# Routing stage: source added by TensorE in PSUM, normalization on ScalarE, scale and bias as two wide VectorE operations, loads one batch further ahead

## Chip, cores and metric

One core of a Trainium2 chip. The metric is the device time of the program in microseconds (us); lower is better.

## The reference, cut to what matters

A chain of layers over 16 sequences of 512 tokens and 256 channels (float32). The change lies in the last layer, in the stage between its attention and its experts:

```python
attn = attn @ Wo + bo
x = _layer_norm(src + attn, ln1_g, ln1_b)       # over the 256 channels, EPS = 1e-05
keys = (x @ router_w + router_b)[..., 0]
expert_idx = jnp.remainder(jnp.floor(keys).astype(jnp.int32), N_EXPERTS)   # N_EXPERTS = 4
ff_out = jnp.zeros_like(x)
for e in range(N_EXPERTS):
    h = jax.nn.relu(x @ W1[e] + b1[e])
    y = h @ W2[e] + b2[e]
    ff_out = ff_out + jnp.where((expert_idx == e)[..., None], y, 0.0)
return _layer_norm(x + ff_out, ln2_g, ln2_b)
```

## The kernel before

The program runs its layers as stages, one after the other, each closed by a clean-up of its semaphores. The routing stage (`route_phase`) takes the sequences one by one as 16 batches of 512 tokens (J = 4 tiles of 128 tokens on the partitions, C = 256 channels in each). For each batch TensorE transposes the attention output into psA, ScalarE copies it to SBUF, and TensorE multiplies by Wo into psY; VectorE adds the source, takes mean and variance, normalizes with scale and bias, and computes the key and the expert of each token. TensorE then counts, with small matmuls, the place of each token in its expert's list, VectorE turns that into slots, and GpSimd scatters the rows (x1, the residual x, the gate and the token's number: 772 floats each) to DRAM. The buffers for rows, source and gate are double, that for the attention output is single; two batches are in flight, and each engine's program order is fixed by its `round_`. During the first four rounds of two batches the stage also loads the experts' weights (two loads of 1 MB per round). The expert stage starts when all rows are scattered.

The change also calls these helpers, which it leaves as they are:

```python
def over_tiles(ap):
    return ap.unsqueeze(1).to_broadcast([P, J, C])

def moments(self, nc, dve, tile, b):          # of class Norm
    for j in range(J):
        last = nc.vector.bn_stats(self.stats[:, j, :], tile(j))
    last.then_inc(self.stats_ready, 1)
    dve.wait_ge(self.stats_ready, b + 1)
    nc.vector.memset(self.pause[:], 0.0)
    for j in range(J):
        last = nc.vector.bn_aggr(self.mv[:, j, :], self.stats[:, j, :])
    last.then_inc(self.mv_ready, 1)

def rsqrt(self, nc, k, pool, b):              # of class Norm
    pool.wait_ge(self.mv_ready, b + 1)
    nc.gpsimd.tensor_tensor(self.ve[:], self.mv[:, :, 1], k.eps[:], ALU.add).then_inc(self.ve_ready, 1)
    pool.wait_ge(self.ve_ready, b + 1)
    nc.gpsimd.tensor_tensor(self.rstd[:], self.ve[:], k.minus_half[:], ALU.pow).then_inc(self.rstd_ready, 1)
```

Of the kernel before, what the change touches and what calls it, by code (L numbers as in the profile page):

```python
# [7 lines left out]
ACT = mybir.ActivationFunctionType  # L8
AX = mybir.AxisListType

P = 128
C = 256
CB = C // P
# [2069 lines left out]
def route_phase(nc, k, d):  # L2083


    with ExitStack() as ctx:
# [12 lines left out]
        att = sb("att", [P, J, C])  # L2099
# [3 lines left out]
        junk = sb("junk", [P, J, C])  # L2103
# [8 lines left out]
        pool_pause = sb("pool_pause", [P, 2])  # L2112
        nxt = k.next_row
        ln1 = Norm(nc, ctx, "rou_ln1")
        psA, psY = ps("psA", [P, CB, T]), ps("psY", [P, J, C])
        psR = ps("psR", [P, T])
        PREFIX, TOTAL = psR[:, 0:J * NE], psR[:, J * NE:(J + 1) * NE]
        weights, att_loaded, init = sem("weights"), sem("att_loaded"), sem("init")
# [4 lines left out]
        t_done, z1g_done, x1_done = sem("t_done"), sem("z1g_done"), sem("x1_done")  # L2123
# [8 lines left out]
        @block.sync  # L2132
        def _(sp):
            sp.dma_start(wo[:], d["Wo"].rearrange("(k p) n -> p k n", p=P)).then_inc(weights, 16)
            for n, ap in rowb.items():
                sp.dma_start(ap[:], d["rows"][ROWS.index(n)].partition_broadcast(P)).then_inc(weights, 16)
            for ap, n in ((before, "before"), (experts, "experts"), (ids, "ids")):
                sp.dma_start(ap[:], d[n]).then_inc(weights, 16)

            def load_attention(b):  # L2140
                sp.dma_start(att[:], k.att_dram[b]).then_inc(att_loaded, 16)

            def load_rows(b, p):
                sp.dma_start(gate[p][:], k.mrows_dram[3, b].partition_broadcast(P)).then_inc(gate_loaded[p], 16)

            def load_source(b, p):
                sp.dma_start(src[p][:], k.src_dram[b]).then_inc(src_loaded[p], 16)

            def step(b, p):
                sp.wait_ge(aT_ps, b + 2)  # L2150
                load_attention(b + 2)

                sp.wait_ge(t_done, b + 1)
                load_source(b + 2, p)
                sp.wait_ge(copied, b + 1)
                load_rows(b + 2, p)

            load_attention(0)
            for p in range(2):
                load_source(p, p)  # L2160
                load_rows(p, p)
            sp.wait_ge(aT_ps, 1)
            load_attention(1)
            with sp.Fori(0, NE) as i:
                for p in range(2):
                    step(2 * i + p, p)

                for w, n in ((k.moe_w1, "moe_W1"), (k.moe_w2, "moe_W2")):
                    sp.dma_start(w[:, bass.ds(i, 1)].rearrange("p o k f -> p (o k) f"),
                                 d[n][bass.ds(i, 1)].rearrange("o (k p) f -> p (o k) f", p=P)).then_inc(k.moe_loaded, 16)  # L2170
            with sp.Fori(NE, rounds - 1) as i:
                for p in range(2):
                    step(2 * i + p, p)

        @block.tensor
        def _(pe):
            def project_out(b):
                pe.wait_ge(att_loaded, 16 * b + 16)
                pe.wait_ge(aT_done, b)
                to_channels(nc, k, psA, att).then_inc(aT_ps, 1)  # L2180
                pe.wait_ge(aT_done, b + 1)
                pe.wait_ge(t_done, b)
                for j in range(J):
                    for cb in range(CB):
                        last = nc.tensor.matmul(psY[:, j, :], aT[:, cb, j * P:(j + 1) * P], wo[:, cb, :],
                                                start=(cb == 0), stop=(cb == CB - 1))
                last.then_inc(y_done, 1)

            def count(b):

                pe.wait_ge(member_done, b + 1)
                pe.wait_ge(slot_done, b)
                for j in range(J):
                    out = PREFIX[:, j * NE:(j + 1) * NE]
                    nc.tensor.matmul(out, before_bf[:], member[:, j, :], start=True, stop=(j == 0))
                    for earlier in range(j):
                        nc.tensor.matmul(out, ones_bf[:], member[:, earlier, :], start=False, stop=(earlier == j - 1))
                for j in range(J):
                    last = nc.tensor.matmul(TOTAL, ones_bf[:], member[:, j, :], start=(j == 0), stop=(j == J - 1))
                last.then_inc(ranks_done, 1)  # L2200

            pe.wait_ge(weights, 112)
            pe.wait_ge(init, 1)
            def round_(i, last=False):
                for p in range(2):
                    count(2 * i + p)
                    if not last:
                        project_out(2 * i + p + 2)

            project_out(0)  # L2210
            project_out(1)
            round_(0)
            with pe.Fori(1, rounds - 1) as i:
                round_(i)
            round_(rounds - 1, last=True)

        @block.scalar
        def _(act):
# [13 lines left out]
            def round_(i, last=False):  # L2232
                for p in range(2):
                    if not (last and p == 1):
                        fill_rows(2 * i + p + 1, i + p, 1 - p)
                    if not last:
                        copy_attention(2 * i + p + 2)

            copy_attention(0)
            fill_rows(0, 0, 0)  # L2240
            copy_attention(1)
            round_(0)
            with act.Fori(1, rounds - 1) as i:
                round_(i)
            round_(rounds - 1, last=True)

        @block.gpsimd
        def _(pool):
            def scatter(b, p):
                pool.wait_ge(slot_done, b + 1)  # L2250
                pool.wait_ge(copied, b + 1)

                nc.gpsimd.tensor_tensor(pool_pause[:, p:p + 1], k.eps[:, 0:1], k.eps[:, 0:1], ALU.add)
                for j in range(J):
                    nc.gpsimd.indirect_dma_start(k.rows_dram, bass.IndirectOffsetOnAxis(ap=slot_i[p][:, j:j + 1], axis=0),
                                                 rows[p][:, j, :], None).then_inc(scattered[p], 16)

            def round_(i, last=False):
                for p in range(2):
                    b = 2 * i + p  # L2260
                    if not (last and p == 1):
                        ln1.rsqrt(nc, k, pool, b + 1)
                    scatter(b, p)

            nc.gpsimd.memset(ones[:], 1.0)
# [4 lines left out]
            ln1.rsqrt(nc, k, pool, 0)  # L2270
# [3 lines left out]
            round_(rounds - 1, last=True)  # L2274
# [4 lines left out]
        def _(dve):  # L2279
            def add_source(b, i, p):  # L2280
                dve.wait_ge(y_done, b + 1)
                dve.wait_ge(src_loaded[p], 16 * (i + 1))
                nc.vector.tensor_tensor(z[p][:], psY[:], src[p][:], ALU.add).then_inc(t_done, 1)
                dve.wait_ge(t_done, b + 1)
                nc.vector.memset(ln1.pause[:], 0.0)
                ln1.moments(nc, dve, lambda j: z[p][:, j, :], b)

            def normalize(b, i, p):

                dve.wait_ge(ln1.rstd_ready, b + 1)  # L2290
                for j in range(J):
                    last = nc.vector.scalar_tensor_tensor(z[p][:, j, :], z[p][:, j, :], ln1.mv[:, j, 0:1],
                                                          rowb["l1_ln1_g"][:], ALU.subtract, ALU.mult)
                last.then_inc(z1g_done, 1)
                dve.wait_ge(z1g_done, b + 1)
# [4 lines left out]
                for j in range(J):  # L2300
                    last = nc.vector.scalar_tensor_tensor(rows[p][:, j, ROW_X1:ROW_X1 + C], z[p][:, j, :],
                                                          ln1.rstd[:, j:j + 1], rowb["l1_ln1_b"][:], ALU.mult, ALU.add)
                last.then_inc(x1_done, 1)

            def choose(b, p):
# [10 lines left out]
                for j in range(J):  # L2316
                    instruction = nc.vector.tensor_tensor_reduce(
                        out=junk[:, j, :], in0=rows[p][:, j, ROW_X1:ROW_X1 + C], in1=rowb["router_w"][:], scale=1.0,
# [39 lines left out]
            def round_(i, last=False):  # L2358
                for p in range(2):
                    b = 2 * i + p  # L2360
                    if not (last and p == 1):
                        add_source(b + 1, i + p, 1 - p)
                    place_rows(b, i, p)
                    if not (last and p == 1):
                        normalize(b + 1, i + p, 1 - p)
                        choose(b + 1, 1 - p)
# [7 lines left out]
            add_source(0, 0, 0)  # L2374
            normalize(0, 0, 0)
# [4 lines left out]
            round_(rounds - 1, last=True)  # L2380
# [425 lines left out]
```

## Time and profile before

| | before |
|---|---|
| median of 3 runs | 3810.72 us (3810.64 to 3813.1) |
| the profiled execution: time, span | 3807.45 us, 3805.7 us |
| busy over the span: PE, PEld, DVE | 88%, 48%, 65% |
| busy over the span: ACT, POOL | 41%, 35% |
| granted TensorE clock, mean of the span | 0.937 |
| routing: start of the first and the last add of the source | 3000.5 us, 3184.3 us |

PE is TensorE's matmuls, PEld its weight loads, DVE VectorE, ACT ScalarE, POOL GpSimd, SPq the queue of SyncE. Busy shares are averages over stages with different limits, so the routing stage is read from rows of its own stretch. Times in a row are busy microseconds, then the mean nanoseconds of one instruction, then the idle time just before them with what released it.

### The profile page before, as it was taken

The page shows a single profiled execution, that of the slowest core. Times are in us where ns is not written, and L with a number is a line of the kernel's source. Part 1 is how long each engine was busy: PE and PEld are TensorE (multiplying, and loading weights), DVE is VectorE, ACT ScalarE, POOL GpSimd, SP SyncE. Part 2 cuts the span into 40 slices and gives each one's busy share as a digit, 9 for nine tenths or more (in the row PEclk, how much of TensorE's full clock was granted, in tenths as well). Part 3 has the DMA queues.
Part 4 walks back from the last instruction along what each step waited for, and adds up shares of the span by engine and source line. Part 5 has one row for each costly group of instructions (what it writes and reads, how often), then busy time and mean ns, then how long its engine had stood idle before and what let it go on. Part 6 is the DMA issues. An engine that isn't in the chain of part 4 may idle for free. (4 is left out here: it accounts for less than half of the span.)

```text
span 3805.7 us, 60997 instructions
## 1 busy us (share of the span) xinstructions
PE 3337.3 (88%) x17120; PEld 1829.8 (48%) x17121; DVE 2464.3 (65%) x5968; ACT 1569.3 (41%) x2157; POOL 1326.7 (35%) x1701
## 2 busy tenths in 40 slices
PE   4999997999968999997898799999999653999998
PEld 3666664765634444443665133333233342666665
DVE  3455664667867877873565688888887475444444
ACT  0333232544525555554343266666666421111111
POOL 1354454436753333332565200000000144344444
PEclk7999998999979999998999699999999776999999
DMA  2000000003473333331455622222221475122221
GB/s 86 21 14 21 21 15 11 10 20 106 144 179 90 101 105 110 105 103 59 143 206 189 125 86 86 74 83 82 81 81 51 145 285 206 62 66 62 65 65 46
DMA packets 252824, 343.56 MB, mean 90 GB/s; under 512 B 36258, under 2 KB 214546, under 8 KB 252562
## 3 DMA queue, kind: packets, MB, share of 16 engines
q1 hardware_dynamic: 239826, 302.06, 25.7%
q0 software_dynamic: 9024, 36.86, 2.5%
q10 hardware_dynamic: 3840, 3.15, 0.6%
q8 instruction: 48, 0.79, 0.1%
q14 instruction: 86, 0.70, 0.1%
HBM read 211.66 MB, written 129.74 MB: 90 GB/s over the span
## 5 line engine op out<-in xcount | busy, mean ns | idle before, releaser
L1680 DVE TENSOR_REDUCE full_mx<-full_psS 128x1 f32<-128x512 f32 x1024 | 649.9, 685 | 86.4 <-PE full_psS L1538 68.9
L1636 ACT ACTIVATE full_pT<-full_psT 128x1024 f32<-128x1024 f32 x512 | 497.1, 1021 | 241.6 <-PE full_psT L1560 238.7
L1240 ACT ACTIVATE causal_pT<-causal_psT 128x1024 f32<-128x1024 f32 (+3 forms) x512 | 334.4, 705 | 230.4 <-PE causal_psT L1168 229.7
L1538 PE MATMUL full_psS<-full_ks,full_qs 96*128 96x512 bf16 x1024 | 366.0, 403 | 33.3 <-DMA full_ks<-parts_dram 20.2
L1348 POOL TENSOR_SCALAR_AFFINE_SELECT causal_pT<-causal_pT 128x256 f32<-128x256 f32 x512 | 205.9, 409 | 407.6 <-ACT causal_pT L1240 403.7
L1291 DVE TENSOR_REDUCE causal_mx<-causal_psS 128x1 f32<-128x384 f32 (+1 forms) x512 | 305.9, 620 | 38.2 <-PE causal_psS L1150 34.2
L1146 PE MATMUL causal_psS<-causal_ks,causal_qs 96*128 96x128 bf16 (+3 forms) x1024 | 283.2, 315 | 39.0 <-DMA causal_ks<-parts_dram 19.8
L1560 PE MATMUL full_psT<-full_qs,full_ks 98*128 98x512 bf16 x1024 | 308.9, 387 | 8.4 <-issue 4.8
L1726 POOL TENSOR_TENSOR full_vp<-full_vd,full_one 128x1024 f32<-128x1024 f32 x16 | 30.3, 1894 | 745.7 <-DMA full_vd<-v_dram 745.7
L1577 PE MATMUL full_psO<-full_pT,full_vp 128*32 128x512 f32 x2048 | 276.5, 612 | 0.2
L1538 PEld LDWEIGHTS full_psS<-full_ks,full_qs 96*128 96x128 bf16 x1024 | 95.3, 98 | 353.9 <-DVE full_mx L1680 250.3
L2581 PE MATMUL exp_psY<-moe_w,exp_hidT 128*128 x1088 | 248.9, 382 | 1.9 <-ACT exp_hidT L2618 1.2
L2565 PE MATMUL exp_psH<-moe_w,exp_x1T 128*128 x544 | 247.2, 598 | 1.8 <-ACT exp_x1T L2613 1.8
L1168 PE MATMUL causal_psT<-causal_qs,causal_ks 98*128 98x512 bf16 (+3 forms) x1024 | 216.8, 304 | 16.1 <-ACT causal_pT L1240 10.1
L434 PE MATMUL ret_psY<-ret_w,ret_gT 128*128 128x256 f32 x1024 | 226.4, 379 | 0.8 <-ACT ret_gT L495 0.8
L424 PE MATMUL ret_psF<-ret_h1T,ret_w 128*128 128x512 f32 x512 | 226.9, 597 | 0.0
L2581 PEld LDWEIGHTS exp_psY<-moe_w,exp_hidT 128*128 128x128 f32 x1088 | 201.3, 190 | 30.8 <-issue 4.8
L1146 PEld LDWEIGHTS causal_psS<-causal_ks,causal_qs 96*128 96x128 bf16 x1024 | 97.6, 99 | 237.2 <-DVE causal_mx L1291 97.3
L434 PEld LDWEIGHTS ret_psY<-ret_w,ret_gT 128*128 128x128 f32 x1024 | 192.1, 190 | 26.6 <-ACT ret_gT L495 1.6
L1287 DVE CUSTOM_DVE_ANT_0 causal_psS<-causal_psS,causal_row_mask 128x128 f32<-128x128 f32 (+1 forms) x512 | 176.1, 374 | 32.3 <-PE causal_psS L1146 27.8
L1181 PE MATMUL causal_psO<-causal_pT,causal_vp 128*32 128x512 f32 (+3 forms) x2048 | 191.3, 445 | 3.6 <-POOL causal_pT L1348 3.0
L2618 ACT ACTIVATE exp_hidT<-exp_psT 128x1024 f32<-128x1024 f32 x68 | 69.6, 1024 | 276.8 <-PE exp_psT L2574 276.8
(265 smaller groups left out, 5880.4 us busy)
## 6 DMA issues: line engine op xcount, KB each, us to landing
exp_rt<-rows_dram SPq DMA_DIRECT2D x68, 386.0 KB, 3.0
parts_dram<-rot_parts SPq DMA_DIRECT2D x16, 1536.0 KB, 6.0
causal_qs<-parts_dram SPq DMA_DIRECT2D x384, 64.0 KB, 2.2
parts_dram<-mid_parts SPq DMA_DIRECT2D x16, 1536.0 KB, 6.0
full_qs<-parts_dram SPq DMA_DIRECT2D x384, 64.0 KB, 2.2
causal_ks<-parts_dram SPq DMA_DIRECT2D x360, 64.0 KB, 2.2
full_ks<-parts_dram SPq DMA_DIRECT2D x360, 64.0 KB, 2.2
x_res<-in_x SPq DMA_DIRECT2D x16, 512.0 KB, 4.1
```

The source lines that it names most:

```text
L424: last = nc.tensor.matmul(psF[:, f % 2, :], w1[:, cb, f * P:(f + 1) * P], h1T[:, cb, :], start=(cb == 0), stop=(cb == CB - 1))
L434: last = nc.tensor.matmul(psY[:, j, :], gT[:, f, j * P:(j + 1) * P], w2[:, f, :], start=(f == 0), stop=(f == FB - 1))
L1146: last = nc.tensor.matmul(out, qs[p][0:KS, h, qt * P:(qt + 1) * P], ks[p][0:KS, h, 0:seen(qt)], start=True, stop=qt < MASKED_BY_DVE)
L1240: nc.scalar.activation(pT[:, u % 2, 2 * pr:2 * pr + 2, first_q(kt):T], psT[:, pr, :, first_q(kt):T], ACT.Exp, scale=HD ** -0.5).then_inc(e ...
L1291: nc.vector.reduce_max(mx[:, qt, h:h + 1], scores, axis=AX.X).then_inc(max_done, 1)
L1538: last = nc.tensor.matmul(out, qs[p][0:KS, h, qt * P:(qt + 1) * P], ks[p][0:KS, h, 0:seen(qt)], start=True, stop=not causal)
L1560: last = nc.tensor.matmul(psT[:, pr, n, first_q(kt):T], ks[p][0:KX, h, kt * P:(kt + 1) * P], qs[p][0:KX, h, first_q(kt):T], start=True, st ...
L1577: last = nc.tensor.matmul(psO[VW * n:VW * (n + 1), first_q(kt):T], vp[p][:, kt, G4 * g + n, :], pT[:, u % 2, n, first_q(kt):T], start=(kt ...
L1636: nc.scalar.activation(pT[:, u % 2, 2 * pr:2 * pr + 2, first_q(kt):T], psT[:, pr, :, first_q(kt):T], ACT.Exp, scale=HD ** -0.5).then_inc(e ...
L1680: nc.vector.reduce_max(mx[:, qt, h:h + 1], psS[:, bank(b - 1, False, ("S", n)), 0:seen(qt)], axis=AX.X).then_inc(max_done, 1)
L2565: last = nc.tensor.matmul(psH[:, n, :], x1T[p][:, cb, :], w1[:, bass.ds(e, 1), cb, n * T:(n + 1) * T].rearrange("p o f -> p (o f)"), start ...
L2581: last = nc.tensor.matmul(psY[:], hidT[:, f, :], w2[:, bass.ds(e, 1), f, :].rearrange("p o f -> p (o f)"), start=(f == 0), stop=(f == FB - 1))
```

## The change

The source enters psY as a matmul with the identity, ahead of the projection, in the same accumulation; psY becomes double. VectorE takes the moments from psY, two batches ahead of the batch that it places. GpSimd computes the shift (minus the mean, times the reciprocal root) beside the reciprocal root. ScalarE reads psY and writes (y * rstd + shift) to z, and VectorE multiplies by the scale and adds the bias, each as one operation over 1024 elements per partition. The attention buffer becomes double, with a semaphore for each half, and loads, transposes and projection run one batch further ahead; `junk` is gone, and the product for the key is written to z.

```diff
--- before.py
+++ after.py
@@ -2096,11 +2096,10 @@
 
         gate = [sb(f"gate{i}", [P, C]) for i in range(2)]
         src = [sb(f"src{i}", [P, J, C]) for i in range(2)]
-        att = sb("att", [P, J, C])
+        att = [sb(f"att{i}", [P, J, C]) for i in range(2)]
         aT = sb("aT", [P, CB, T])
         z = [sb(f"z{i}", [P, J, C]) for i in range(2)]
         rows = [sb(f"rows_out{i}", [P, J, ROW]) for i in range(2)]
-        junk = sb("junk", [P, J, C])
         key, key_f, above = sb("key", [P, J]), sb("key_f", [P, J]), sb("above", [P, J])
         key_i, expert_i, expert_f = sb("key_i", [P, J], I32), sb("expert_i", [P, J], I32), sb("expert_f", [P, J])
 
@@ -2109,18 +2108,21 @@
         place = sb("place", [P, J, NE])
         slot = sb("slot", [P, J])
         slot_i = [sb(f"slot_i{i}", [P, J], I32) for i in range(2)]
-        pool_pause = sb("pool_pause", [P, 2])
+        pool_pause = sb("pool_pause", [P, 4])
         nxt = k.next_row
         ln1 = Norm(nc, ctx, "rou_ln1")
-        psA, psY = ps("psA", [P, CB, T]), ps("psY", [P, J, C])
+        minus_one, minus_mean, shift = sb("minus_one", [P, J]), sb("minus_mean", [P, J]), sb("shift", [P, J])
+        psA, psY = ps("psA", [P, CB, T]), [ps(f"psY{i}", [P, J, C]) for i in range(2)]
         psR = ps("psR", [P, T])
         PREFIX, TOTAL = psR[:, 0:J * NE], psR[:, J * NE:(J + 1) * NE]
-        weights, att_loaded, init = sem("weights"), sem("att_loaded"), sem("init")
+        weights, init = sem("weights"), sem("init")
+        att_loaded = [sem(f"att_loaded{i}") for i in range(2)]
         gate_loaded = [sem(f"gate_loaded{i}") for i in range(2)]
         src_loaded = [sem(f"src_loaded{i}") for i in range(2)]
         scattered = [sem(f"scattered{i}") for i in range(2)]
         aT_ps, aT_done, y_done = sem("aT_ps"), sem("aT_done"), sem("y_done")
-        t_done, z1g_done, x1_done = sem("t_done"), sem("z1g_done"), sem("x1_done")
+        mean_done, shift_done = sem("mean_done"), sem("shift_done")
+        z_done, z1g_done, x1_done = sem("z_done"), sem("z1g_done"), sem("x1_done")
         copied, member_done = sem("copied"), sem("member_done")
         key_step, slot_step = sem("key_step"), sem("slot_step")
         ranks_done, slot_done = sem("ranks_done"), sem("slot_done")
@@ -2137,53 +2139,66 @@
             for ap, n in ((before, "before"), (experts, "experts"), (ids, "ids")):
                 sp.dma_start(ap[:], d[n]).then_inc(weights, 16)
 
-            def load_attention(b):
-                sp.dma_start(att[:], k.att_dram[b]).then_inc(att_loaded, 16)
-
-            def load_rows(b, p):
+            def load_attention(b, p):
+                if not (isinstance(b, int) and b < 2):
+                    sp.wait_ge(aT_ps, b - 1)
+                sp.dma_start(att[p][:], k.att_dram[b]).then_inc(att_loaded[p], 16)
+
+            def load_source(b, p):
+                if not (isinstance(b, int) and b < 2):
+                    sp.wait_ge(y_done, b - 1)
+                sp.dma_start(src[p][:], k.src_dram[b]).then_inc(src_loaded[p], 16)
+
+            def load_gate(b, p):
+                if not (isinstance(b, int) and b < 2):
+                    sp.wait_ge(copied, b - 1)
                 sp.dma_start(gate[p][:], k.mrows_dram[3, b].partition_broadcast(P)).then_inc(gate_loaded[p], 16)
 
-            def load_source(b, p):
-                sp.dma_start(src[p][:], k.src_dram[b]).then_inc(src_loaded[p], 16)
-
-            def step(b, p):
-                sp.wait_ge(aT_ps, b + 2)
-                load_attention(b + 2)
-
-                sp.wait_ge(t_done, b + 1)
-                load_source(b + 2, p)
-                sp.wait_ge(copied, b + 1)
-                load_rows(b + 2, p)
-
-            load_attention(0)
+            def round_(i):
+                for p in range(2):
+                    b = 2 * i + p
+                    load_attention(b + 4, p)
+                    load_source(b + 3, 1 - p)
+                    load_gate(b + 2, p)
+
             for p in range(2):
+                load_attention(p, p)
                 load_source(p, p)
-                load_rows(p, p)
-            sp.wait_ge(aT_ps, 1)
-            load_attention(1)
+                load_gate(p, p)
+            load_attention(2, 0)
+            load_source(2, 0)
+            load_attention(3, 1)
             with sp.Fori(0, NE) as i:
-                for p in range(2):
-                    step(2 * i + p, p)
+                round_(i)
 
                 for w, n in ((k.moe_w1, "moe_W1"), (k.moe_w2, "moe_W2")):
                     sp.dma_start(w[:, bass.ds(i, 1)].rearrange("p o k f -> p (o k) f"),
                                  d[n][bass.ds(i, 1)].rearrange("o (k p) f -> p (o k) f", p=P)).then_inc(k.moe_loaded, 16)
-            with sp.Fori(NE, rounds - 1) as i:
-                for p in range(2):
-                    step(2 * i + p, p)
+            with sp.Fori(NE, rounds - 2) as i:
+                round_(i)
+            load_source(B - 1, 1)
+            load_gate(B - 2, 0)
+            load_gate(B - 1, 1)
 
         @block.tensor
         def _(pe):
-            def project_out(b):
-                pe.wait_ge(att_loaded, 16 * b + 16)
+            def project_out(b, i, p):
+                pe.wait_ge(att_loaded[p], 16 * (i + 1))
                 pe.wait_ge(aT_done, b)
-                to_channels(nc, k, psA, att).then_inc(aT_ps, 1)
+                to_channels(nc, k, psA, att[p]).then_inc(aT_ps, 1)
+                pe.wait_ge(src_loaded[p], 16 * (i + 1))
+                if not (isinstance(b, int) and b < 2):
+                    pe.wait_ge(z_done, b - 1)
+                first_of_bank = range(0, J, 2)
+                for j in first_of_bank:
+                    nc.tensor.matmul(psY[p][:, j, :], k.ident[:], src[p][:, j, :], start=True, stop=False)
                 pe.wait_ge(aT_done, b + 1)
-                pe.wait_ge(t_done, b)
                 for j in range(J):
+                    if j not in first_of_bank:
+                        nc.tensor.matmul(psY[p][:, j, :], k.ident[:], src[p][:, j, :], start=True, stop=False)
                     for cb in range(CB):
-                        last = nc.tensor.matmul(psY[:, j, :], aT[:, cb, j * P:(j + 1) * P], wo[:, cb, :],
-                                                start=(cb == 0), stop=(cb == CB - 1))
+                        last = nc.tensor.matmul(psY[p][:, j, :], aT[:, cb, j * P:(j + 1) * P], wo[:, cb, :],
+                                                start=False, stop=(cb == CB - 1))
                 last.then_inc(y_done, 1)
 
             def count(b):
@@ -2201,18 +2216,21 @@
 
             pe.wait_ge(weights, 112)
             pe.wait_ge(init, 1)
-            def round_(i, last=False):
+
+            def round_(i, rest=B):
                 for p in range(2):
                     count(2 * i + p)
-                    if not last:
-                        project_out(2 * i + p + 2)
-
-            project_out(0)
-            project_out(1)
+                    if rest - p > 3:
+                        project_out(2 * i + p + 3, i + 1 + p, 1 - p)
+
+            project_out(0, 0, 0)
+            project_out(1, 0, 1)
+            project_out(2, 1, 0)
             round_(0)
-            with pe.Fori(1, rounds - 1) as i:
+            with pe.Fori(1, rounds - 2) as i:
                 round_(i)
-            round_(rounds - 1, last=True)
+            round_(rounds - 2, rest=4)
+            round_(rounds - 1, rest=2)
 
         @block.scalar
         def _(act):
@@ -2229,78 +2247,95 @@
                 nc.scalar.activation(rows[p][:, :, ROW_X:ROW_X + C], k.x[:, bass.ds(b * J, J), :], ACT.Copy
                                      ).then_inc(copied, 1)
 
-            def round_(i, last=False):
+            def normalize(b, p):
+                act.wait_ge(shift_done, b + 1)
+                if not (isinstance(b, int) and b < 2):
+                    act.wait_ge(member_done, b - 1)
+                for j in range(J):
+                    last = nc.scalar.activation(z[p][:, j, :], psY[p][:, j, :], ACT.Identity,
+                                                scale=ln1.rstd[:, j:j + 1], bias=shift[:, j:j + 1])
+                last.then_inc(z_done, 1)
+
+            def round_(i, rest=B):
                 for p in range(2):
-                    if not (last and p == 1):
-                        fill_rows(2 * i + p + 1, i + p, 1 - p)
-                    if not last:
-                        copy_attention(2 * i + p + 2)
+                    b = 2 * i + p
+                    left = rest - p
+                    if left > 3:
+                        copy_attention(b + 3)
+                    if left > 2:
+                        normalize(b + 2, p)
+                    if left > 1:
+                        fill_rows(b + 1, i + p, 1 - p)
 
             copy_attention(0)
+            copy_attention(1)
+            normalize(0, 0)
+            copy_attention(2)
+            normalize(1, 1)
             fill_rows(0, 0, 0)
-            copy_attention(1)
             round_(0)
-            with act.Fori(1, rounds - 1) as i:
+            with act.Fori(1, rounds - 2) as i:
                 round_(i)
-            round_(rounds - 1, last=True)
+            round_(rounds - 2, rest=4)
+            round_(rounds - 1, rest=2)
 
         @block.gpsimd
         def _(pool):
-            def scatter(b, p):
+            def scatter(b, p, spare):
                 pool.wait_ge(slot_done, b + 1)
                 pool.wait_ge(copied, b + 1)
 
-                nc.gpsimd.tensor_tensor(pool_pause[:, p:p + 1], k.eps[:, 0:1], k.eps[:, 0:1], ALU.add)
+                nc.gpsimd.tensor_tensor(pool_pause[:, spare:spare + 1], k.eps[:, 0:1], k.eps[:, 0:1], ALU.add)
                 for j in range(J):
                     nc.gpsimd.indirect_dma_start(k.rows_dram, bass.IndirectOffsetOnAxis(ap=slot_i[p][:, j:j + 1], axis=0),
                                                  rows[p][:, j, :], None).then_inc(scattered[p], 16)
 
-            def round_(i, last=False):
+            def scale_and_shift(b):
+                ln1.rsqrt(nc, k, pool, b)
+                nc.gpsimd.tensor_tensor(minus_mean[:], ln1.mv[:, :, 0], minus_one[:], ALU.mult).then_inc(mean_done, 1)
+                pool.wait_ge(mean_done, b + 1)
+                pool.wait_ge(ln1.rstd_ready, b + 1)
+                nc.gpsimd.tensor_tensor(shift[:], minus_mean[:], ln1.rstd[:], ALU.mult).then_inc(shift_done, 1)
+
+            def round_(i, rest=B):
                 for p in range(2):
-                    b = 2 * i + p
-                    if not (last and p == 1):
-                        ln1.rsqrt(nc, k, pool, b + 1)
-                    scatter(b, p)
-
+                    if rest - p > 2:
+                        scale_and_shift(2 * i + p + 2)
+                    scatter(2 * i + p, p, p if rest > 2 else 2 + p)
+
+            nc.gpsimd.memset(minus_one[:], -1.0)
             nc.gpsimd.memset(ones[:], 1.0)
             for p in range(2):
                 last = nc.gpsimd.memset(rows[p][:, :, ROW_ID:ROW], 0.0)
             last.then_inc(init, 1)
             pool.wait_ge(init, 1)
-            ln1.rsqrt(nc, k, pool, 0)
+            scale_and_shift(0)
+            scale_and_shift(1)
             round_(0)
             with pool.Fori(1, rounds - 1) as i:
                 round_(i)
-            round_(rounds - 1, last=True)
+            round_(rounds - 1, rest=2)
             for p in range(2):
                 pool.wait_ge(scattered[p], 64 * rounds)
 
         @block.vector
         def _(dve):
-            def add_source(b, i, p):
+            def moments(b, p):
                 dve.wait_ge(y_done, b + 1)
-                dve.wait_ge(src_loaded[p], 16 * (i + 1))
-                nc.vector.tensor_tensor(z[p][:], psY[:], src[p][:], ALU.add).then_inc(t_done, 1)
-                dve.wait_ge(t_done, b + 1)
-                nc.vector.memset(ln1.pause[:], 0.0)
-                ln1.moments(nc, dve, lambda j: z[p][:, j, :], b)
-
-            def normalize(b, i, p):
-
-                dve.wait_ge(ln1.rstd_ready, b + 1)
-                for j in range(J):
-                    last = nc.vector.scalar_tensor_tensor(z[p][:, j, :], z[p][:, j, :], ln1.mv[:, j, 0:1],
-                                                          rowb["l1_ln1_g"][:], ALU.subtract, ALU.mult)
-                last.then_inc(z1g_done, 1)
-                dve.wait_ge(z1g_done, b + 1)
+                dve.wait_ge(z_done, b)
+                ln1.moments(nc, dve, lambda j: psY[p][:, j, :], b)
+
+            def scale(b, i, p):
+
+                dve.wait_ge(z_done, b + 1)
+                nc.vector.tensor_tensor(z[p][:], z[p][:], over_tiles(rowb["l1_ln1_g"][:]), ALU.mult).then_inc(z1g_done, 1)
                 if not (isinstance(i, int) and i == 0):
                     dve.wait_ge(scattered[p], 64 * i)
                 nc.vector.tensor_copy(rows[p][:, :, ROW_ID:ROW_ID + 1].bitcast(I32),
                                       ids[:, bass.ds(b * J, J)].unsqueeze(2))
-                for j in range(J):
-                    last = nc.vector.scalar_tensor_tensor(rows[p][:, j, ROW_X1:ROW_X1 + C], z[p][:, j, :],
-                                                          ln1.rstd[:, j:j + 1], rowb["l1_ln1_b"][:], ALU.mult, ALU.add)
-                last.then_inc(x1_done, 1)
+                dve.wait_ge(z1g_done, b + 1)
+                nc.vector.tensor_tensor(rows[p][:, :, ROW_X1:ROW_X1 + C], z[p][:], over_tiles(rowb["l1_ln1_b"][:]),
+                                        ALU.add).then_inc(x1_done, 1)
 
             def choose(b, p):
 
@@ -2315,7 +2350,7 @@
                 dve.wait_ge(x1_done, b + 1)
                 for j in range(J):
                     instruction = nc.vector.tensor_tensor_reduce(
-                        out=junk[:, j, :], in0=rows[p][:, j, ROW_X1:ROW_X1 + C], in1=rowb["router_w"][:], scale=1.0,
+                        out=z[p][:, j, :], in0=rows[p][:, j, ROW_X1:ROW_X1 + C], in1=rowb["router_w"][:], scale=1.0,
                         scalar=k.cols[:, COLS["router_b"][0]:COLS["router_b"][0] + 1], op0=ALU.mult, op1=ALU.add,
                         accum_out=key[:, j:j + 1])
                 follow(instruction)
@@ -2355,14 +2390,15 @@
                 nc.vector.memset(ln1.pause[:], 0.0)
                 assert taken[0] == SLOT_STEPS
 
-            def round_(i, last=False):
+            def round_(i, rest=B):
                 for p in range(2):
                     b = 2 * i + p
-                    if not (last and p == 1):
-                        add_source(b + 1, i + p, 1 - p)
+                    left = rest - p
+                    if left > 2:
+                        moments(b + 2, p)
                     place_rows(b, i, p)
-                    if not (last and p == 1):
-                        normalize(b + 1, i + p, 1 - p)
+                    if left > 1:
+                        scale(b + 1, i + p, 1 - p)
                         choose(b + 1, 1 - p)
 
             dve.wait_ge(weights, 112)
@@ -2371,13 +2407,14 @@
             nc.vector.tensor_copy(before_bf[:], before[:])
 
             nc.vector.tensor_scalar(nxt[:], experts[:], float(k.CAP), None, ALU.mult)
-            add_source(0, 0, 0)
-            normalize(0, 0, 0)
+            moments(0, 0)
+            moments(1, 1)
+            scale(0, 0, 0)
             choose(0, 0)
             round_(0)
             with dve.Fori(1, rounds - 1) as i:
                 round_(i)
-            round_(rounds - 1, last=True)
+            round_(rounds - 1, rest=2)
 
 
 def expert_phase(nc, k, d, out):
```

## Rows read from the trace of the kernel before

**Rows 1.** View of line L2283: durations (min/median/max), first and last start, its idle time.

```profile
L2283 DVE TENSOR_TENSOR rou_z<-rou_psY,rou_src x16: 1216/1224/1225, 3000.5 to 3184.3; 128x1024 f32<-128x1024 f32 x16
...
  PE rou_psY L2185: 22.5, 5
```

**Rows 2.** Groups of instructions by line and shape: count | busy us, mean ns | idle before.

```profile
L2185 PE MATMUL rou_psY<-rou_wo,rou_aT 128*128 128x256 f32 x256 | 84.9, 503 | 48.8 <-ACT rou_aT L2222 48.8
...
L693 ACT ACTIVATE mix_z<-x_res,mix_shift,mix_ln_rstd 128x256 f32 x52 | 26.9, 592 | 0.0
L2292 DVE SCALAR_TENSOR_TENSOR rou_z<-rou_z,rou_ln_mv,rou_rowb_l_ln_g 128x256 f32<-128x256 f32 x64 | 26.8, 480 | 8.9 <-POOL rou_ln_rstd L186 8.9
L2301 DVE SCALAR_TENSOR_TENSOR rou_rows_out<-rou_z,rou_ln_rstd,rou_rowb_l_ln_b 128x256 f32<-128x256 f32 x64 | 26.7, 479 | 0.0
...
L2228 ACT ACTIVATE rou_rows_out<-rou_gate 128x1024 f32<-128x1024 f32 x16 | 16.9, 1056 | 131.9 <-DMA rows_dram<-rou_rows_out,rou_slot_i 131.9
```

**Rows 3.** Busy us by stretch: PE, PEld, DVE, ACT, POOL; granted clock, DMA share, GB/s.

```profile
3050.00:3100.00 50.00, 26.55 (x138) 21.10 (x136) 39.20 (x162) 11.66 (x12) 22.24 (x28) 0.73 0.81 292
```

## The prediction

> The routing stage takes 16 batches; the add of the source starts at 3000.5 us for the first and 3184.3 us for the last, 12.25 us per batch [rows 1]. VectorE sets that pace: it was busy 39.20 of 50 us in the stretch shown [rows 3], and waited only 22.5 us for the projection [rows 1]. ScalarE's long waits are for the scatter of the rows [rows 2]; they hide behind VectorE until the copy for the projection, queued behind them, comes late.
>
> Removed from VectorE per batch: the 1.22 us add [rows 1] and four plus four narrow operations, (26.8 + 26.7) / 16 = 3.3 us [rows 2]. Added: two wide ones, which I estimate by the wide add at 1.2 us each [rows 1]. Net 2.2 us, and some 0.6 us more because VectorE no longer stops for the reciprocal root (8.9 / 16) [rows 2]. ScalarE gains four activations at up to 0.59 us [rows 2], which fit into its waits. TensorE gains four matmuls beside eight, which are recorded as sixteen instructions and take 84.9 / 16 = 5.3 us [rows 2], so some 2.7 us; it was busy 26.55 of 50 us [rows 3], so there is room, and the deeper loads take the 22.5 us mostly away.
>
> Not all arrives. The engines of the DMA were 0.81 busy while weights also loaded [rows 3], which allows little under 10 to 11 us per batch in the first half; in the second half the scatter, whose buffer must be free again two batches later, should hold the batch near 9.5 us. Sum: 8 x 11 + 8 x 9.5 = 164 us for 16 batches, against 196; less a few microseconds of a longer start, about 27 us saved.
>
> The strongest way to the other side: TensorE keeps its granted clock of 0.73 [rows 3], its eight further instructions land in series with ScalarE's copy, whose queue now also holds the normalization behind the scatter, and a batch takes 13 us: 3822 us.
>
> I predict 3784 us, 8 in 10 between 3772 and 3798. Chances: faster by over 0.2% 0.9, within 0.2% 0.06, slower by over 0.2% 0.04.

## The result and the profile after

The changed kernel takes 3790.12 us (median of 4 runs, 3787.1 to 3792.66), the kernel before 3811.91 us beside it: ratio 0.9941, 95% interval 0.9924 to 0.9958. That is 21.8 us less.

The routing stage, from its first load (Wo) to the first load of the expert stage, took 226.7 us before (2984.11 to 3210.83 us) and 208.1 us after (2981.72 to 3189.82 us), 18.6 us less; the two profiled executions differ by 18.8 us (3807.45 and 3788.62 us). A batch's pace is read from the cast of its slots: the first is at 3015.31 us before and 3014.41 us after, the last at 3196.89 us and 3175.99 us. The 15 intervals take 181.6 us before and 161.6 us after. They fall into two parts: eight intervals in which the experts' weights also load, and seven without. Busy time of the changed kernel by stretch follows (columns as in the rows of before: PE, PEld, DVE, ACT, POOL, then granted clock, DMA share, GB/s), first the stretch that was shown of before [rows 3], then these two parts:

```profile
3050.00:3100.00 50.00, 37.20 (x204) 30.28 (x204) 34.45 (x139) 21.92 (x34) 31.12 (x42) 0.83 0.94 338
...
3014.41:3107.35 92.94, 63.12 (x364) 51.42 (x364) 64.19 (x264) 38.77 (x57) 54.54 (x73) 0.81 0.91 326
3107.35:3175.99 68.64, 38.97 (x250) 32.10 (x250) 52.55 (x213) 29.75 (x43) 46.77 (x58) 0.77 0.67 228
```

VectorE fell from 39.20 to 34.45 us of 50 while TensorE rose from 26.55 to 37.20 us and the DMA engines from 0.81 to 0.94 [rows 3]. Beside the weights a batch takes 92.9 / 8 = 11.6 us (before 13.0 us), without them 68.6 / 7 = 9.8 us (before 11.1 us). The groups by line and shape, where those of before are [rows 2] and the add of [rows 1]:

```profile
L2200 PE MATMUL rou_psY<-rou_wo,rou_aT 128*128 128x256 f32 x256 | 68.5, 403 | 3.0 <-ACT rou_aT L2240 3.0
...
L2255 ACT ACTIVATE rou_z<-rou_psY,rou_shift,rou_ln_rstd 128x256 f32<-128x256 f32 x64 | 30.9, 563 | 38.1 <-POOL rou_shift L2298 38.1
...
L2194 PE MATMUL rou_psY<-rou_src,ident_sb 128*128 128x256 f32 x64 | 22.4, 485 | 6.3 <-DMA rou_src<-src_dram 6.1
...
L2198 PE MATMUL rou_psY<-rou_src,ident_sb 128*128 128x256 f32 x64 | 20.5, 404 | 0.0
L2337 DVE TENSOR_TENSOR rou_rows_out<-rou_z,rou_rowb_l_ln_b 128x1024 f32<-128x1024 f32 x16 | 19.6, 1224 | 0.0
L2331 DVE TENSOR_TENSOR rou_z<-rou_z,rou_rowb_l_ln_g 128x1024 f32<-128x1024 f32 x16 | 19.5, 1219 | 0.6
...
L2246 ACT ACTIVATE rou_rows_out<-rou_gate 128x1024 f32<-128x1024 f32 x16 | 17.0, 1062 | 12.0 <-DMA rows_dram<-rou_rows_out,rou_slot_i 12.0
...
L2295 POOL TENSOR_TENSOR rou_minus_mean<-rou_ln_mv,rou_minus_one 128x4 f32<-128x4 f32 x16 | 10.6, 662 | 0.0
L2298 POOL TENSOR_TENSOR rou_shift<-rou_minus_mean,rou_ln_rstd 128x4 f32<-128x4 f32 x16 | 8.2, 512 | 1.3
```

The add (19.6 us) and the narrow operations (53.5 us) are gone from VectorE and two wide ones (39.1 us) have come: 34 us less. The projection's wait for the copy fell from 48.8 to 3.0 us. VectorE's waits in the stage show where the 34 us became 20 (181.6 to 161.6 us) (who waited, for whom: us in total, times, longest):

```profile
DVE rou_rows_out L2334 <- DMA rows_dram<-rou_rows_out,rou_slot_i: 25.5, 10, 6.9
DVE rou_ln_stats L172 <- PE rou_psY L2200: 22.6, 6, 9.4
```

VectorE waits 25.5 us for a row buffer that the scatter still reads, 17.5 us of it beside the weights and 8.0 us after them; before it was 0.8 us. Its wait for psY is 22.6 us in sum as before [rows 1], but 14.1 us of it now falls in the first two batches and 8.4 us in four later ones. So part of the time is now the return of the row buffer, where before it was VectorE's own work and a late psY.

### The profile page after: what moved, and what is told of

The parts are those of the page before. It is cut to its first block and busy times, and to the rows that moved or that the text cites. A ratio compares the mean times of both kernels' runs of the same rounds, so it can differ in the third digit from the quotient of the medians.

```text
span 3786.7 us, 61224 instructions
## 1 busy us (share of the span) xinstructions
PE 3345.4 (88%) x17248; PEld 1840.9 (49%) x17249; DVE 2431.1 (64%) x5840; ACT 1600.2 (42%) x2221; POOL 1348.9 (36%) x1734
## 5 line engine op out<-in xcount | busy, mean ns | idle before, releaser
L424 PE MATMUL ret_psF<-ret_h1T,ret_w 128*128 128x512 f32 x512 | 226.7, 596 | 0.0
L2655 ACT ACTIVATE exp_hidT<-exp_psT 128x1024 f32<-128x1024 f32 x68 | 69.6, 1024 | 277.7 <-PE exp_psT L2611 277.7
```

The costliest lines, as they stand in the source:

```text
L424: last = nc.tensor.matmul(psF[:, f % 2, :], w1[:, cb, f * P:(f + 1) * P], h1T[:, cb, :], start=(cb == 0), stop=(cb == CB - 1))
```

## Why every second interval was long before

Beside the weights, the intervals before were 11.2, 15.4, 11.2, 15.0, 11.2, 13.7, 11.2 and 15.2 us. Each of the four intervals of 13.7 us and more holds one wait of VectorE for psY. Three of them are these (start, duration, instruction, idle time before it):

```profile
3038.14 1.22 DVE L2283 TENSOR_TENSOR rou_z<-rou_psY,rou_src 128x1024 f32<-128x1024 f32 x1 [3.37 <-PE rou_psY L2185]
...
3064.32 1.22 DVE L2283 TENSOR_TENSOR rou_z<-rou_psY,rou_src 128x1024 f32<-128x1024 f32 x1 [3.56 <-PE rou_psY L2185]
...
3089.20 1.23 DVE L2283 TENSOR_TENSOR rou_z<-rou_psY,rou_src 128x1024 f32<-128x1024 f32 x1 [2.27 <-PE rou_psY L2185]
```

With the fourth, 3.80 us at 3115.61 us, they are 13.0 of the 22.5 us [rows 1]; the other 9.6 us is the wait for the first batch. The timeline shows what leads to the fourth:

```profile
3106.28 1.06 ACT L2228 ACTIVATE rou_rows_out<-rou_gate 128x1024 f32<-128x1024 f32 x1 [13.62 <-DMA rows_dram<-rou_rows_out,rou_slot_i]
...
3108.19 1.00 ACT L2222 ACTIVATE rou_aT<-rou_psA 128x1024 f32<-128x1024 f32 x1
3109.24 6.23 PE L2185 MATMUL rou_psY<-rou_wo,rou_aT 128*128 128x256 f32 x16 [6.42 <-ACT rou_aT L2222]
...
3115.61 1.22 DVE L2283 TENSOR_TENSOR rou_z<-rou_psY,rou_src 128x1024 f32<-128x1024 f32 x1 [3.80 <-PE rou_psY L2185]
```

ScalarE stood 13.62 us in front of the rows' filling, waiting for a scatter. The attention copy, behind the two filling copies in its order, could have started when the transposes ended near 3102.8 us. The projection began late and took 6.23 us (3.72 us at its quickest in this stage), and VectorE waited for it.

## Experiments

Two theories for what paid: (1) VectorE's lighter work; (2) order and depth, that is, the copy no longer behind the scatter wait. All kernels are timed beside the kernel before on the same chip: 3811.08 us for the first four, 3809.07 us for the last two.

### depth_only: the pipelining alone

```diff
-        att = sb("att", [P, J, C])
+        att = [sb(f"att{i}", [P, J, C]) for i in range(2)]
-        psA, psY = ps("psA", [P, CB, T]), ps("psY", [P, J, C])
+        psA, psY = ps("psA", [P, CB, T]), [ps(f"psY{i}", [P, J, C]) for i in range(2)]
...
-                        fill_rows(2 * i + p + 1, i + p, 1 - p)
-                    if not last:
-                        copy_attention(2 * i + p + 2)
+                    if left > 3:
+                        copy_attention(b + 3)
+                    if left > 1:
+                        fill_rows(b + 1, i + p, 1 - p)
...
-                        project_out(2 * i + p + 2)
+                        project_out(2 * i + p + 3, i + 1 + p, 1 - p)
```

> The kernel before, with only the pipelining of the change: two attention buffers, two psY, loads, transposes, copy and projection one batch further ahead, and the copy ahead of the rows' filling in ScalarE's order. VectorE's work is that of before, 11.3 us per batch. Theory 1 (VectorE's lighter work is what paid): VectorE waited only 22.5 us for the projection in all, mostly in the start, so at most 5 us come off and the kernel takes 3806 us or more. Theory 2 (order and depth paid): before, the scheduled slots of the weight-loading half came 13.0 us apart, every second one 15 us, since the attention copy stood behind the wait for the scatter; with the copy ahead of it all come 11.3 to 11.5 us apart, and 12 to 16 us come off: 3796 to 3800 us, most of what the whole change gave.

Measured: 3797.61 us, ratio 0.9967 (0.9954 to 0.9979): 13.5 us less. The two parts in its trace:

```profile
3016.40:3110.30 93.90, 57.90 (x302) 45.34 (x301) 80.47 (x328) 23.16 (x24) 44.46 (x57) 0.76 0.92 324
3110.30:3187.81 77.51, 37.03 (x210) 28.59 (x208) 67.41 (x276) 17.56 (x18) 38.22 (x48) 0.68 0.54 205
```

and of the kernel before:

```profile
3015.31:3119.40 104.09, 57.09 (x311) 45.68 (x312) 80.51 (x329) 23.43 (x24) 44.66 (x57) 0.72 0.81 296
3119.40:3196.89 77.49, 41.42 (x229) 32.25 (x227) 67.40 (x276) 16.58 (x17) 38.23 (x48) 0.71 0.56 214
```

VectorE's busy time is the same to 0.1 us. All 10.2 us come off beside the weights (104.1 to 93.9 us), none after (77.5 us in both); with a start longer by 1.8 us, the whole stage took 218.3 us, 8.5 us less. VectorE waits for psY only once, 12.1 us for the first batch: the 13.0 us in the long intervals are gone. The intervals are now 11.2 to 12.4 us, ScalarE's wait in front of the filling fell from 131.9 to 36.9 us, and a wait that is left no longer delays a copy:

```profile
3095.86 1.02 ACT L2231 ACTIVATE rou_aT<-rou_psA 128x1024 f32<-128x1024 f32 x1 [6.82 <-PE rou_psA L201]
3096.93 3.72 PE L2191 MATMUL rou_psY<-rou_wo,rou_aT 128*128 128x256 f32 x16 [1.11 <-ACT rou_aT L2231]
...
3101.11 1.06 ACT L2237 ACTIVATE rou_rows_out<-rou_gate 128x1024 f32<-128x1024 f32 x1 [4.23 <-DMA rows_dram<-rou_rows_out,rou_slot_i]
```

Theory 2 holds for this part, and theory 1's bound of 5 us is broken: it took VectorE's 22.5 us for a wait mostly in the start, where only 9.6 us of it lies. The run bundles the copy's place in the order with the second buffers; which of them would do alone wasn't tried.

### depth_and_source: the source on TensorE added to it

```diff
+                first_of_bank = range(0, J, 2)
+                for j in first_of_bank:
+                    nc.tensor.matmul(psY[p][:, j, :], k.ident[:], src[p][:, j, :], start=True, stop=False)
...
-                nc.vector.tensor_tensor(z[p][:], psY[p][:], src[p][:], ALU.add).then_inc(t_done, 1)
...
-                ln1.moments(nc, dve, lambda j: z[p][:, j, :], b)
+                ln1.moments(nc, dve, lambda j: psY[p][:, j, :], b)
```

> The same as depth_only, and the source enters psY by TensorE's identity matmul; VectorE loses its wide add, 1.24 us per batch, reads psY for moments and normalization, and still normalizes itself in two times four narrow operations, one batch ahead. Theory 1: it lies 15 to 20 us below depth_only (16 times 1.24 us). Theory 2: the slots are then near 10 us apart where the data paths allow, but the weight-loading half stays at 11 to 11.6 us; it lies 6 to 10 us below depth_only, near 3790 us, and the last step of the change (normalization on ScalarE, moments two batches ahead) adds under 4 us.

Measured: 3790.22 us, ratio 0.9944 (0.9924 to 0.9963), 7.4 us below depth_only and the same as the whole change. (The source's loads also run one batch further ahead here; in depth_only they don't.) Its four runs took 3779.91 to 3793.08 us, depth_only's six 3792.87 to 3803.27 us.

```profile
3019.80:3108.50 88.70, 67.88 (x370) 55.88 (x368) 70.52 (x312) 24.42 (x25) 43.22 (x56) 0.83 0.94 341
3108.50:3178.55 70.05, 41.60 (x250) 34.68 (x250) 60.09 (x265) 18.38 (x19) 38.02 (x48) 0.76 0.62 224
```

Here VectorE's work does pay where it is the limit: 7.5 us without the weights (77.5 to 70.0 us, seven intervals), 5.2 us beside them. The medians and the stages do not divide the gain alike:

| kernel | its median below that of the kernel before | routing stage, in its one trace |
|---|---|---|
| before | | 226.7 us |
| depth_only | 13.5 us | 218.3 us |
| depth_and_source | 20.9 us | 204.0 us |
| whole change | 21.8 us | 208.1 us |

By the medians the pipelining gave 13.5 us and the source 7.4 us (theory 2's 6 to 10 us); by the stages it was 8.5 and 14.3 us (near theory 1's 15 to 20 us). Both steps pay in both measures. Which is the larger isn't settled, since the ratios' intervals overlap (0.9954 to 0.9979 and 0.9924 to 0.9963) and each stage is one trace.

The last step, normalization on ScalarE, takes VectorE's busy time in the second part from 60.09 to 52.55 us, but the part only from 70.0 to 68.6 us, and the first part grows from 88.7 to 92.9 us. The waits show a likely reason:

```profile
ACT rou_rows_out L2246 <- DMA rows_dram<-rou_rows_out,rou_slot_i: 25.8, 10, 6.8
...
DVE rou_rows_out L2316 <- DMA rows_dram<-rou_rows_out,rou_slot_i: 5.9, 4, 2.2
```

VectorE's wait for the row buffer is 5.9 us here and 25.5 us after the last step, 19.6 us more, while ScalarE's falls from 25.8 to 12.0 us. The last step takes 6.3 and 7.5 us of busy time off VectorE in the two parts, so that wait is enough to take its saving back.

### few_weights and four_row_buffers: what holds the changed kernel

few_weights loads only expert 0's weights in the stage and uses them for all rows:

```diff
-            with sp.Fori(0, NE) as i:
+            with sp.Fori(0, 1) as i:
```

> The changed kernel, with the weight loads of experts 1 to 3 left out of the routing stage (2 MB are loaded there where it was 8 MB) and the weights of expert 0 used for all rows. If the rest of the forecast gain is lost because the DMA engines are shared with the weights, the first eight slots come 9.5 to 10 us apart where they were 11.6 us, and 12 to 15 us more come off: near 3776 us. If it is lost to the time from one scatter to the next use of its buffer whatever else is moved, the slots stay within 0.7 us of 11.6 us and the kernel within 6 us of the changed one's 3790 us.

Measured: 3781.04 us, ratio 0.9923 (0.9907 to 0.9940), 9.1 us below the changed kernel. The routing stage took 203.2 us, 4.9 us less; from there to the end it took 591.7 us, where all kernels that leave the expert stage alone took 594.4 to 596.9 us. This edit also changes which weights the expert stage reads.

```profile
3019.19:3107.10 87.91, 62.74 (x369) 51.87 (x370) 63.70 (x265) 39.26 (x57) 56.07 (x73) 0.84 0.79 273
3107.10:3174.57 67.47, 36.71 (x246) 30.43 (x244) 52.69 (x213) 29.16 (x42) 47.05 (x58) 0.78 0.66 232
```

The first part falls from 92.9 to 87.9 us, 11.0 us per batch, between the two expectations; VectorE still waits 22.5 us for row buffers. The shared transfers are some of it: 0.6 us per batch of the 1.8 us by which these batches are longer than those without weights.

four_row_buffers has four buffers for the rows and the slots; each expert's weights go into the same place, and the last ones are used for all rows:

```diff
-        rows = [sb(f"rows_out{i}", [P, J, ROW]) for i in range(2)]
+        rows = [sb(f"rows_out{i}", [P, J, ROW]) for i in range(4)]
...
-        slot_i = [sb(f"slot_i{i}", [P, J], I32) for i in range(2)]
+        slot_i = [sb(f"slot_i{i}", [P, J], I32) for i in range(4)]
```

> The changed kernel with four row buffers and slot lists where there were two; to make room, the weights of the four experts are loaded one after the other into the place of one, all 8 MB of them, and the last of them is used for all rows. If the wait for a row buffer (25.5 us on VectorE, 12.0 us on ScalarE in the changed kernel) is what holds the batches back, both waits vanish, the slots come 8.5 to 9.5 us apart after the weights and under 11 us beside them, and 12 to 20 us more come off: 3770 to 3778 us. If the transfers themselves are the limit, the wait moves to the loads or to the scatter and less than 5 us come off.

Measured: 3775.22 us, ratio 0.9914 (0.9898 to 0.9931), 14.9 us below the changed kernel. Of that the routing stage gives 9.6 us (198.5 where it was 208.1 us); from there to the end, where this edit changes the weights too, it took 589.9 us where it was 596.9 us. No engine waits for a row buffer any more, and

```profile
3016.61:3111.80 95.19, 60.87 (x370) 49.39 (x371) 63.05 (x265) 39.03 (x57) 57.28 (x73) 0.82 0.89 317
3111.80:3168.17 56.37, 34.72 (x246) 28.49 (x244) 51.69 (x214) 28.93 (x42) 47.77 (x58) 0.83 0.74 273
```

the part without weights falls from 68.6 to 56.4 us, 8.1 us per batch, with VectorE busy 51.69 us of it: there the buffer was what held the batch. Beside the weights nothing is gained (95.2 against 92.9 us). Its intervals are 8.3, 8.3, 22.0, 8.6, 8.3, 8.3, 22.5 and 8.9 us, and its wait has moved to the loads:

```profile
DVE rou_ln_stats L172 <- PE rou_psY L2206: 42.2, 4, 14.1
...
PE rou_psY L2200 <- DMA rou_src<-src_dram: 25.5, 4, 12.5
```

My expectation of under 11 us there was wrong. Without most of the weights a wait for the row buffer is left, and without the wait for the row buffer one for the loads: two limits seem to lie one behind the other in that part. A kernel without both wasn't run.

### no_shift and late_scatter: does the ScalarE step cost through the scatter's start?

The timeline of the changed kernel after one cast of the slots:

```profile
3118.52 0.17 DVE L2388 CAST rou_slot_i<-rou_slot 128x4 int32<-128x4 f32 x1
3118.73 1.22 DVE L2331 TENSOR_TENSOR rou_z<-rou_z,rou_rowb_l_ln_g 128x1024 f32<-128x1024 f32 x1
...
3119.30 0.71 POOL L2295 TENSOR_TENSOR rou_minus_mean<-rou_ln_mv,rou_minus_one 128x4 f32<-128x4 f32 x1
...
3119.99 1.23 DVE L2337 TENSOR_TENSOR rou_rows_out<-rou_z,rou_rowb_l_ln_b 128x1024 f32<-128x1024 f32 x1
3120.09 1.18 POOL L2298 TENSOR_TENSOR rou_shift<-rou_minus_mean,rou_ln_rstd 128x4 f32<-128x4 f32 x1
3121.23 0.19 POOL L2288 TENSOR_TENSOR rou_pool_pause<-eps 128x1 f32<-128x1 f32 x1
...
3121.59 1.06 POOL L2290 DMA_INDIRECT rows_dram<-rou_rows_out,rou_slot_i  x1 [0.17 <-issue]
```

The scatter starts 3.1 us after the cast here, and 2.3 to 3.1 us after it in the first fourteen batches of this kernel; in those of depth_and_source it is 0.6 to 1.0 us (3129.52 to 3130.16 us in one). In no_shift GpSimd leaves out L2295 and L2298, and ScalarE adds zero:

```diff
-                nc.gpsimd.tensor_tensor(minus_mean[:], ln1.mv[:, :, 0], minus_one[:], ALU.mult).then_inc(mean_done, 1)
-                pool.wait_ge(mean_done, b + 1)
-                pool.wait_ge(ln1.rstd_ready, b + 1)
-                nc.gpsimd.tensor_tensor(shift[:], minus_mean[:], ln1.rstd[:], ALU.mult).then_inc(shift_done, 1)
```

> The changed kernel without the two small GpSimd operations that form the shift (minus mean, times the reciprocal root), ahead of each scatter; ScalarE adds zero in their place, so the mean is not subtracted. Theory A: normalization on ScalarE gave nothing in the sum because its preparation on GpSimd starts each scatter later (2.4 us from the slots' cast to the first scatter, where it is 0.6 us with VectorE's normalization) and the row buffer comes back later. Then the scatter starts about 1.2 us earlier after the cast, VectorE's wait for a row buffer falls from 25.5 us to under 17 us, and the routing stage shrinks from 208.1 us by 4 to 10 us. Theory B: the wait is set by transfers alone and by VectorE running ahead into it; then wait and stage stay within 3 us of 25.5 us and 208.1 us.

Measured: 3787.20 us, ratio 0.9944 (0.9931 to 0.9956). The stage took 204.5 us, 3.6 us less, and VectorE's wait for a row buffer 19.3 us; both just miss theory A's bounds, and theory B's too. The scatter started 1.65 us after the cast (3062.71 to 3064.36 us in one batch), only 0.8 us earlier than the 2.4 us assumed, since the next GpSimd operation, 0.19 us elsewhere, now took 0.80 us beside VectorE's wide one. The edit also lets ScalarE's normalization start earlier, so its 3.6 us aren't the scatter's alone.

late_scatter changes only the scatter's start: it puts two operations of GpSimd into depth_and_source ahead of each scatter but the last:

```diff
                         ln1.rsqrt(nc, k, pool, b + 1)
+                        nc.gpsimd.tensor_tensor(idle_a[:], k.eps[:], k.minus_half[:], ALU.pow).then_inc(idled, 1)
+                        pool.wait_ge(idled, 2 * b + 1)
+                        nc.gpsimd.tensor_tensor(idle_b[:], idle_a[:], k.eps[:], ALU.mult).then_inc(idled, 1)
+                        pool.wait_ge(idled, 2 * b + 2)
```

> depth_and_source with two idle GpSimd operations (a power and a product of 4 elements per partition, some 1.3 us) ahead of each scatter, and nothing else. Theory A: each scatter starts some 1.3 us later after the slots' cast (0.6 us in depth_and_source), VectorE's and ScalarE's waits for a row buffer grow from 5.9 and 25.8 us, and the routing stage grows from 204.0 us by 4 to 12 us. Theory B: the stage stays within 3 us of 204.0 us, since the batch is set by VectorE's own 10.2 us and the scatter has room.

Measured: 3789.81 us, ratio 0.9953 (0.9940 to 0.9966). The scatter started 2.0 us after the cast on average, where it was 0.75 us in depth_and_source. Its stage took 209.5 us where depth_and_source's took 204.0 us, and the waits grew from 5.9 and 25.8 us:

```profile
ACT rou_rows_out L2247 <- DMA rows_dram<-rou_rows_out,rou_slot_i: 34.1, 10, 7.5
...
DVE rou_rows_out L2321 <- DMA rows_dram<-rou_rows_out,rou_slot_i: 11.1, 4, 3.1
```

Both traces lean to theory A, by 3.6 and 5.5 us of stage. The timed ratios don't separate either kernel from its partner (0.9944 and 0.9941; 0.9953 and 0.9944, with intervals of 0.0025 and more). So a later scatter is a likely part of what the ScalarE step lost, and its share stays open.

## Why the prediction was right

**The outcome.** I forecast 3784 us (3772 to 3798), 27 us saved, with the rest of VectorE's relief lost to the DMA and to the row buffer. Measured were 3790.12 us and 21.8 us saved. The total lay in the range; its path was right in part.

**The main cause.** Two parts of the change pay, and both are shown. The first is pipelining. With two attention buffers, two psY, work one batch further ahead and the attention copy ahead of the rows' filling, but VectorE's work unchanged, the kernel took 3797.61 us (ratio 0.9967, 0.9954 to 0.9979, 13.5 us less). Before, ScalarE stood up to 14.6 us in front of the filling, waiting for the scatter, with the copy for the projection behind it. Every second batch while the experts' weights loaded then came 13.7 to 15.4 us after the last one; with the pipelining none came later than 12.4 us. Whether the copy's place in the order would do without the second buffers wasn't tried. The second is the source in TensorE's accumulation, which takes a 1.22 us add per batch off VectorE: with it added, and the source loaded one batch further ahead, the kernel took 3790.22 us, 7.4 us less (runs of 3779.91 to 3793.08 us against 3792.87 to 3803.27 us). By the medians the pipelining is two thirds of the gain; by the length of the routing stage, in one trace each, it is 8.5 us against 14.3 us for the source, so their shares stay open. The third part, normalization on ScalarE with two wide VectorE operations, added nothing that can be measured: 3790.12 us with it.

**VectorE sets the pace, and loses net 2.2 us per batch.** The sizes were right: the wide operations took 1.22 us each, and VectorE lost 34 us of work in 16 batches. But VectorE alone set the pace only in the second half of the stage, without weights (11.1 us per batch). While the weights loaded, the late copy set every second batch. The prediction named that wait in one clause and gave it no term of its own; it lumped both halves into 12.25 us per batch. Of the work taken off VectorE, the part that went to ScalarE brought nothing.

**The deeper loads take VectorE's 22.5 us of waiting for the projection mostly away.** This held for one part of the wait and failed for the other. Before, 9.6 us of it fell in the first batch and 13.0 us in the four long batches. With the pipelining alone the 13.0 us were gone and 12.1 us were left in the first batch. In the whole change VectorE waited 22.6 us again, 14.1 us in the first two batches and 8.4 us in four later ones.

**TensorE has room.** Right: the source's matmuls took 42.9 / 16 = 2.7 us per batch, as forecast. From 3050 to 3100 us TensorE's busy time rose from 26.55 to 37.20 us and its granted clock from 0.73 to 0.83. The slower case, 13 us per batch at the clock of before, did not come.

**The DMA in the first half, 10 to 11 us per batch (the sum took 11).** It came out at 11.6 us, a term 5 us too small over eight batches. With only a quarter of the weights loaded it was 11.0 us, with four row buffers and all the weights 11.9 us: transfers and buffer seem to limit each other there, and neither alone accounts for it.

**The row buffer in the second half, near 9.5 us.** Near, at 9.8 us; the prediction gave 9.5 us without a working, so the closeness of the figure is in part luck. The cause is shown: with four row buffers in place of two these batches took 8.1 us, and VectorE's wait for a row buffer (8.0 us in this half, 25.5 us in the whole stage) was gone. That kernel took 3775.22 us, 14.9 us below the changed one, but only 9.6 us of it in the routing stage; it also reads other weights in the expert stage.

**Open.** How much of the ScalarE step's loss comes from the scatter starting later. Two small GpSimd operations fewer ahead of each scatter made the stage 3.6 us shorter; two more made it 5.5 us longer in a kernel without the ScalarE step. Each is one trace, and the timed medians don't separate them.

## What to carry to other kernels

An engine's wait for a far-away buffer also delays whatever stands behind it in that engine's order. Here the copy that feeds the next projection, moved ahead of such a wait together with second buffers, gave 13.5 us without moving any arithmetic: look for this first. When work is taken off the busiest engine, compute the next loop it will run into (here the scatter of a double buffer, 9.8 us per batch), since that gives the gain, not the microseconds removed. Split a stage where other traffic starts or stops, and add up each part by itself; do the same with a wait's total, which here hid 13.0 us inside the loop behind 9.6 us at its start.

## What the runs showed of the hardware

A GpSimd operation of four elements per partition, 0.20 us alone, took up to 1.18 us beside a wide VectorE tensor_tensor. In one batch of the changed kernel the two that form the shift (L2295 and L2298) ended at 3120.01 us and 3121.27 us, each 0.05 to 0.06 us after the VectorE operation beside it (3119.95 and 3121.22 us), while VectorE's kept its 1.22 us. The Trainium skill (SBUF — State Buffer, "Who interferes with whom") states that a VectorE instruction with two inputs in SBUF contends with a GpSimd instruction that reads SBUF, and that the order of issue decides which of the two is blocked. By that rule, the trace agrees where GpSimd's operation is the later one. The other way round it shows no delay: the wide operation at 3118.73 us began while GpSimd's power (3118.27 us, 1.04 us long) was under way, and still took 1.22 us. The two small operations of the shift, on the way to the scatter, cost (10.6 + 8.2) / 16 = 1.2 us per batch, where two at 0.20 us would be 0.4 us.

Four indirect scatters take GpSimd 4 x 1.02 us (median) per batch and 17.3 / 16 = 1.1 us between them, in the kernel with the deeper pipeline and the source on TensorE. How long their data took to land went with the other traffic: while the weights loaded it was 7.6 us after issue (median), there as in the kernel before, and without them 4.6 us there and 3.2 us before.
